# x's statistics, deviation and normalisation one unit earlier in the projection stage of an attention and FFN layer

### What is the reference?

```python
xn = _layernorm(x)                        # per row, E = 1024
q = _ln(silu(xn @ Wq).reshape(B, L, H, D), q_g, q_b)     # H = 16 heads of D = 64
kv = silu(xn @ Wkv)
k = _ln(kv[..., :C].reshape(B, L, H, D), k_g, k_b)       # _ln: mean and variance per head
v = kv[..., C:]
...                                       # window scores, softmax, weighted sum of v, silu(out @ Wout)
x = x + attention + ffn(xn)               # ffn: w1, rounding, piecewise linear gelu, w2
```

### What does the change do?

`x_stats`, `x_dev` and `x_norm` of tiles 4 to 16 are done one unit earlier; the transposes of x stay in their units. The three lags were odd, so that the steps fell into odd units; they are now even. The root of a pair of heads (`if i - 1 in ends` on ScalarE) is taken in even units in this part of the list. No instruction is added or taken away in the program.

```diff
-        stats_at = steps(7, {})
-        dev_at = steps(5, {})
-        norm_at = steps(5, {})
+        stats_at = steps(8, {})
+        dev_at = steps(6, {})
+        norm_at = steps(6, {})
         turn_at = steps(2, {15: 27, 16: 29})
```

### Where does the old version spend its time?

How to read it: one execution, slowest core, us unless ns; L and a number is a source line. 1 busy time by engine, 2 the same in 40 slices (tenths; PEclk the granted TensorE clock), 3 DMA queues, 4 the chain that set the end, 5 groups by cost and what they waited for, 6 DMA issues and landing times.

```text
span 933.4 us, 17622 instructions; the slowest of 8 cores (919.9 to 933.4 us)
## 1 busy us (share of the span) xinstructions
PE 783.8 (84%) x5808; PEld 368.6 (39%) x5808; DVE 663.4 (71%) x855; ACT 612.4 (66%) x841; POOL 369.6 (40%) x265
## 2 busy tenths in 40 slices
PE   0776778757456888869899999999999999999998
PEld 0333333323323455533333444444444444444443
DVE  3499988875828799928887776777758688876522
ACT  1489999988833466557777777676666766757300
POOL 1033344232524344128777744434344444434100
PEclk9989998889779899979999999999999999999999
DMA  8964442321405663569986542242523425233692
GB/s 183 186 111 91 91 85 54 69 46 23 69 2 101 130 139 108 121 124 196 211 190 183 154 151 79 91 147 80 158 80 105 134 78 160 79 109 106 194 323 103
DMA packets 80937, 113.07 MB, mean 121 GB/s; under 512 B 7728, under 2 KB 56880, under 8 KB 80592
## 3 DMA queue, kind: packets, MB, share of 16 engines
q1 hardware_dynamic: 62752, 83.48, 30.2%
q0 software_dynamic: 15072, 25.23, 17.8%
q10 hardware_dynamic: 3024, 3.24, 1.0%
HBM read 116.15 MB, written 29.39 MB: 156 GB/s over the span
## 4 chain that ended last, share of the span: by engine, by line
PE 40%; DMA 5%; issue 4%; DVE 4%; ACT 2%; SPq 0%; DVEq 0%; ACTq 0%
PE PA L1016 21%; PE PB L312 15%; DMA out<-xe 3%; PE PT L999 3%; PE PA L312 2%; DMA xe<-res 2%; DVE ghi L1050 1%; DVE att L1101 1%; ACT ghi L1136 1%; ACT att L1142 1%; DVE hm L1094 0%; DVE yq L1054 0%; ACT ix L1118 0%; SPq L924 0%; ACT glo L1133 0%
## 5 line engine op out<-in xcount | busy, mean ns | idle before, releaser
L1163 POOL TENSOR_TENSOR ghi<-ghi,glo 128x512 f32<-128x512 f32 x128 | 182.5, 1426 | 213.6 <-ACT ghi L1136 213.4
L312 PE MATMUL PB<-xnT,w1t 128*128 128x512 bf16 x768 | 181.4, 379 | 6.1 <-DVE hm L1094 6.1
L389 POOL TENSOR_TENSOR sv<-sv,bmean 128x1024 f32<-128x1024 f32 (+1 forms) x33 | 67.9, 2074 | 173.0 <-DVE bvar L438 173.0
L1118 ACT ACTIVATE ix<-PB,b1i 128x512 bf16<-128x512 f32 x96 | 65.9, 687 | 107.0 <-PE PB L312 75.4
L1050 DVE SCALAR_TENSOR_TENSOR ghi<-hm,ghi 128x512 f32<-128x512 int32 x128 | 121.8, 952 | 0.0
L1094 DVE SCALAR_TENSOR_TENSOR hm<-PB,b1s,ix 128x512 int32<-128x512 f32 x96 | 72.1, 751 | 69.9 <-ACT ix L1118 65.1
L1016 PE MATMUL PA<-w2t,hidA 128*128 128x512 bf16 x496 | 118.1, 379 | 0.0
L312 PEld LDWEIGHTS PB<-xnT,w1t 128*128 128x128 bf16 x768 | 74.6, 98 | 98.2 <-issue 9.4
L1054 DVE SCALAR_TENSOR_TENSOR yq<-glo,ghi 128x512 int32<-128x512 f32 x128 | 94.8, 741 | 0.2
L1133 ACT ACTIVATE glo<-ix,cg 128x512 f32<-128x512 bf16 x128 | 90.9, 710 | 0.3
L1136 ACT ACTIVATE ghi<-ix,cg 128x512 f32<-128x512 bf16 x128 | 90.8, 709 | 0.0
(11 more groups left out here) (113 smaller groups left out, 1265.4 us busy)
## 6 DMA issues: line engine op xcount, KB each, us to landing
w2t<-w2b SPq DMA_DIRECT2D x98, 256.0 KB, 3.0
xr<-xm SPq DMA_DIRECT2D x16, 512.0 KB, 4.9
w2b<-w POOLq DMA_DIRECT2D x16, 512.0 KB, 7.4
w1t<-w POOLq DMA_DIRECT2D x8, 1024.0 KB, 13.7
xe<-xm SPq DMA_DIRECT2D x32, 256.0 KB, 5.1
res<-att SPq DMA_DIRECT2D x32, 256.0 KB, 5.7
w2big<-w2b SPq DMA_DIRECT2D x14, 512.0 KB, 11.7
vw<-v_s SPq DMA_DIRECT2D x32, 192.0 KB, 3.5
```

Source lines behind the costliest of these rows:

```text
L312: ins = pe.matmul(ps1(g), w1t[:, W1POS[i // 4] * 4096 + kc * 512 + (i % 4) * 128:W1POS[i // 4] * 4096 + kc * 512 + (i % 4 + 1) * 128], xnT ...
L389: gp.tensor_tensor(s, s, m.unsqueeze(2).broadcast_to([np_, H, D]), ALU.subtract).then_inc(p_c, 1)
L1118: a.activation(ix[g % 3][:], ps1(g), AF.Identity, bias=b1i[:, g % FC:g % FC + 1], scale=1.0).then_inc(f_ix, 1)
L1163: gp.tensor_tensor(ghi[g % 3][:], ghi[g % 3][:], glo[g % 3][:], ALU.subtract).then_inc(f_dg, 1)
```

### How fast was the old version?

| what | before |
|---|---|
| time, median of 3 runs | 937.25 us (936.94 to 939.34) |
| the profiled execution: time, span of its slowest core | 934.96 us, 933.4 us |
| PE, DVE, ACT, POOL busy, of the span | 84%, 71%, 66%, 40% |
| ACT busy from 82 to 188 us | 103.67 of 106.00 us |
| PE busy from 82 to 188 us | 78.78 of 106.00 us |
| granted TensorE clock, 82 to 135 and 135 to 188 us | 0.94 and 0.87 |

### Faster or slower?

New time over old: 0.964, so faster.

The changed kernel takes 904.24 us (median of four, 899.12 to 908.89) against 937.25 us before (median of three): 33 us less, a ratio of 0.964, 95% interval 0.957 to 0.971. Executions in the chip's slower state (1019.88 us here and 998.58 us beside the experiments, both of the kernel before) are left out of all times. The forecast was 918 us with a range of 909 to 928: the direction holds, the size does not. The two profiled executions differ a little more than the medians do: spans of 933.4 and 897.5 us, 35.9 us.

A forecast was written before the change was run, and what follows sets the result against it. ScalarE was taken as the stage's limit, busy 51.80 of 53.00 us. Two units were to fall from 13.31 to 11.2 to 11.9 us, about 1.7 us saved eleven times, 19 us: 918 us, 8 in 10 between 909 and 928.

The forecast's parts named there:

- ScalarE is the limit, and 26 loads of 1.283 us go: Stage of the change: ScalarE bounds it; 13 table loads ahead of x's roots and 13 ahead of silu go, 33 us.
- DVE's normalisation leaves GpSimd's shadow: In each two units, x's normalisation starts some 4 us after the variance, taking 0.81 not 2.42 us; DVE about 10.9 us.
- the turn at 11.2 to 11.9 us, by a wait for TensorE's products: Two units fall from 13.31 us only this far, as up to 1.2 us of waiting for TensorE's products appears.
- The count: Repeating two-unit turns of the stage: about 1.7 us saved in each, eleven times, 19 us.
- Nothing behind the stage holds the gain back: After the stage: nothing waits for a load that would hold the saving back.
- The way to a slower time, TensorE falling to its lower clock: TensorE waits more, its clock drops for whole groups, ScalarE waits some 3 us per two units: 942 us; slower: 0.03.

### Why was the prediction right in direction and too small?

**The main cause.** In a turn of two units, 13.31 us, ScalarE worked almost without a wait and DVE had 12.3 us of work, one just behind the other. The change relieves both: 2.57 us of table loads leave ScalarE, and 1.6 us leave DVE because its normalisation of x no longer meets GpSimd's subtraction (0.81 us against 2.42 us). The turn shown falls from 13.31 to 10.60 us. Neither relief does it alone. With both roots in one unit but the normalisation left beside GpSimd a turn took 12.20 us and the kernel 926.57 us, 9.2 us less than before; with the normalisation moved but the loads kept a turn stayed at 13.31 us and the kernel took 930.78 us, 5.0 us less, won outside the repeating turns. In a turn the single reliefs are worth 1.11 us and nothing, both together 2.71 us; in the kernel both together bring 33 us, more than twice the sum of 14.

**ScalarE is the limit, and 26 loads of 1.283 us go: right.** 26 loads went, 33.4 us of its time. The Trainium skill's page "ScalarE: Activation LUTs" (section "What ACT_TABLE_LOAD costs") says the same 1283 ns for a load and adds a drain of about 1380 ns, 2.66 us for each switch. By that, as an estimate, two switches fewer would give back 5.3 us in a turn. No run here shows the drain: a load starts within 0.02 us of the end of the activation ahead of it, the next activation within 0.02 us of the load's end, and the turn fell by 2.71 us, little more than the 2.57 us of two loads.

**DVE's normalisation leaves GpSimd's shadow: right, and needed.** It was forecast to begin some 4 us behind the variance, and begins 4.1 us behind it (variance at 106.75, normalisation at 110.86 us), as the second subtraction ends. The eight normalisations of 128 rows from 72 to 172 us now take 0.81 us each. DVE's instructions in a turn add up to 10.61 us, where 10.9 was forecast (12.3 less the 1.61 us that the normalisation saves is 10.7, so 0.2 us of the forecast had no source), and the turn is 10.60. DVE is now as full as ScalarE, whose own work from its first load to its last square takes 10.45 us (107.02 to 117.47; about 10.7 was forecast) and which then waits 0.15 us for DVE's variance. The Trainium skill's page "SBUF — State Buffer" (section "Who interferes with whom") says that DVE and GpSimd share a pair of ports and that a DVE instruction in a two-port mode, which tensor_scalar can enter, contends for it: whoever issues first holds it for the whole instruction and the other blocks. The traces agree as far as they go (the normalisation is a tensor_scalar; in which mode it ran no row shows): where the two meet, the normalisation takes 2.41 us and GpSimd's two subtractions 1.89 and up to 2.35 us; apart they take 0.81 and 1.90 us each. The sums over heads beside GpSimd kept their 1.21 us.

**The step that failed: the turn at 11.2 to 11.9 us, by a wait for TensorE's products that did not come.** Up to 1.2 us of a turn were set aside for ScalarE waiting on a product, priced with a q product of 4.82 us. Rows of the kernel before on which this rests, and one that was left aside:

```profile
100.18 3.62 PE L618 MATMUL PA<-wq,xnT 128*128 128x512 bf16 x16
...
138.57 0.61 PE L587 MATMUL PT<-cI,nb 128*128 128x128 bf16 x8 [1.97 <-ACT xnT L514]
...
139.54 1.28 ACT L556 ACT_TABLE_LOAD   x1
...
140.47 4.82 PE L618 MATMUL PA<-wq,xnT 128*128 128x512 bf16 x16
```

In that turn 5.75 us pass from the end of ScalarE's copies (139.54) to the end of the product (145.29), against 4.6 us that would be left of ScalarE's work beside it. But 4.82 us was the price of a product at a lowered clock: already in the kernel before, q products took 3.62 us elsewhere (at 100.18 us, for one). In the changed kernel every product from 72 to 172 us takes 3.62 us, and the granted clock there is 1.00 against 0.91, so that TensorE runs at the upper of its two levels, 2.4 GHz, all through the stretch. The product ends 4.19 us after the copies (110.84 to 115.03), ScalarE needs 4.46 us for its own work (to 115.30), and there is no wait for a product in the stretch. At a lowered clock the wait is real: with x's steps one unit later than before instead of earlier, on a core whose granted clock was 0.81, it was 0.60 us in each turn and the turn 11.18 us, the lower edge of what was forecast, against 10.60 us on a core at 1.00.

Why the clock stays up is not isolated. The rows show TensorE waiting less: 1.97 us in a turn before for ScalarE's copy of x, 0.86 us after, and ahead of all transposes from 72 to 172 us 29.0 us before and 18.0 us after. In the runs with one relief alone these waits are 24.6 and 27.7 us and the clock 0.93 and 0.95. But on the core at 0.81 they are only 7.9 us, so that shorter waits alone did not keep the clock up there.

**The count: eleven turns right, too little for each, and nothing outside them.** The saving was taken for eleven turns of 1.7 us, 19 us. Eleven turns brought 2.6 us each, 28.8 us. What lies outside them was put at nothing and brought 7.1 us: 4.5 us in the tail, where the last tile's root and its two loads had stood between two silus and its normalisation had held TensorE for 2.40 us, 1.0 us in the turn before the eleven and 1.6 us ahead of it.

**Nothing behind the stage holds the gain back: right.** From the last silu of the stage to the end both profiled executions need 688.3 us.

**The way to a slower time, TensorE falling to its lower clock: not met.** The clock rose instead, from 0.91 to 1.00.

**Being earlier is not the cause.** With the same steps one unit later than before, so that they again share the heads' unit, the turn was the same 10.60 us on the cores at full clock, and the kernel took 912.07 us. Of the 7.8 us that it lost to the changed kernel a part is in the tail, where TensorE waits 5.86 us for the last tile; another part is a lowered clock on some cores in two of its four executions (the other two took 906.28 and 907.56 us). The two parts are not separated.

### What carries over to other kernels?

When a limiting engine is relieved, add up the next engine's work in one turn, with what each instruction would take in its new neighbourhood: two engines close together have to be relieved together; here the gain of the pair was more than twice the sum of the single gains. Functions that need the same table on ScalarE belong side by side, across independent chains of work too; moving a step by one unit can be enough. A duration measured beside a wait (a product at a lowered clock, a normalisation beside GpSimd) is not the price that it has once the wait is gone; the same instruction elsewhere in the same trace may show the other price, as the product of 3.62 us did here.

### What did the runs show of the hardware?

A scaling of 128x1024 from float32 to bf16 with two scalars per row took 0.81 us on DVE by itself and 2.41 us when it began 0.02 to 0.04 us behind a GpSimd subtraction of 128x1024 in float32; the subtraction next in line took up to 2.35 instead of 1.90 us. The bn_stats (0.68 us) and the sums over heads (1.21 us) ran beside the same subtraction at their usual time. A root on ScalarE followed a root of another chain with no load between them (108.31 and 108.54 us in the changed kernel), and copies out of PSUM between the roots and the next silu needed none either.
